# Splitting a slot's score and value matmuls into two interleaved halves in a graph attention kernel

**Profiler page.** The page is one execution under the profiler, slowest core; times in us unless marked ns, Lnnn a source line. Parts: engine busy times, 40 slices in busy tenths (PEclk is TensorE's granted clock), DMA queues, the critical chain, the costliest instruction groups (busy, mean ns, idle before and its releaser), DMA issues.

```text
span 806.7 us, 16991 instructions
## 1 busy us (share of the span) xinstructions
PE 795.6 (99%) x5214; PEld 719.2 (89%) x5214; DVE 645.6 (80%) x1382; ACT 339.1 (42%) x594; POOL 251.7 (31%) x295
## 2 busy tenths in 40 slices
PE   8999999999999999999999999999999999999997
PEld 7987899999999999999999999989999999999986
DVE  4777877888888878888887878888887878888876
ACT  3442533344444443444444333444444433444442
POOL 0004133333232333333322333333323333332321
PEclk9999999999999999999999999999999999999999
DMA  8302687887879798787878798787878898787863
GB/s 230 97 31 53 187 251 226 247 246 215 234 207 247 203 255 251 220 239 207 238 213 236 215 260 238 226 237 212 227 226 222 233 250 241 223 232 220 245 171 86
DMA packets 153686, 171.37 MB, mean 212 GB/s; under 512 B 46913, under 2 KB 129473, under 8 KB 153665
## 3 DMA queue, kind: packets, MB, share of 16 engines
q1 hardware_dynamic: 153664, 171.11, 75.9%
HBM read 101.32 MB, written 69.73 MB: 212 GB/s over the span
## 4 chain that ended last, share of the span: by engine, by line
PE 96%; DVE 2%; issue 1%; ACT 0%; POOL 0%; POOLq 0%; DVEq 0%
PE ps L504 32%; PE ps L505 31%; PE ps L506 31%; PE ps L526 1%; DVE turned L936 1%; PE ps L518 0%; DVE score L905 0%; PE ps L620 0%; PE ps L563 0%; PE ps L593 0%; ACT score L729 0%; DVE pt_lo L943 0%; DVE xs_lo L837 0%; ACT xs_hi L689 0%; DVE wq_t L841 0%
## 5 line engine op out<-in xcount | busy, mean ns | idle before, releaser
L444 POOL TENSOR_SCALAR score<-adj_in 128x1024 f32<-128x1024 uint8 x128 | 135.2, 1056 | 508.0 <-DVE pt_lo L943 400.9
L740 ACT ACTIVATE pt_hi<-score 128x512 fp32r<-128x512 f32 x250 | 157.7, 631 | 322.0 <-PE ps L506 313.8
L504 PE MATMUL ps<-val,pt_hi 128*128 128x256 f32 x1024 | 285.5, 279 | 1.1 <-DVE pt_lo L943 0.8
L505 PE MATMUL ps<-val,pt_hi 128*128 128x256 f32 x1024 | 282.9, 276 | 0.0
L506 PE MATMUL ps<-val,pt_lo 128*128 128x256 f32 x1024 | 282.9, 276 | 0.0
L905 DVE CUSTOM_DVE_ANT_0 score<-ps,score 128x512 f32<-128x512 f32 x256 | 173.8, 680 | 84.5 <-PE ps L506 82.4
L504 PEld LDWEIGHTS ps<-val,pt_hi 128*128 128x128 f32 x1024 | 192.3, 188 | 13.5 <-DVE pt_lo L943 3.1
L505 PEld LDWEIGHTS ps<-val,pt_hi 128*128 128x128 f32 x1024 | 192.3, 188 | 11.4
L506 PE MATMUL ps<-kt_hi,mt_lo 128*128 128x512 f32 x512 | 202.4, 395 | 0.0
L505 PE MATMUL ps<-kt_lo,mt_hi 128*128 128x512 f32 x512 | 202.4, 395 | 0.0
L504 PE MATMUL ps<-kt_hi,mt_hi 128*128 128x512 f32 x512 | 201.6, 394 | 0.0
(11 more groups left out here) (98 smaller groups left out, 577.6 us busy)
## 6 DMA issues: line engine op xcount, KB each, us to landing
spare<-turned SPq DMA_DIRECT2D x125, 512.0 KB, 4.3
score<-spare SPq DMA_DIRECT2D x500, 128.0 KB, 3.8
adj_in<-in_adj_dram SPq DMA_DIRECT2D x64, 256.0 KB, 3.5
x_in<-in_x_dram SPq DMA_DIRECT2D x8, 512.0 KB, 4.0
m_in<-in_L_gnn_masked_x_dram SPq DMA_DIRECT2D x64, 64.0 KB, 2.9
fin_in<-in_L_gnn_masked_x_dram SPq DMA_DIRECT2D x32, 128.0 KB, 2.1
fin_in<-in_x_dram SPq DMA_DIRECT2D x32, 128.0 KB, 4.5
out_dram<-y SPq DMA_DIRECT2D x32, 128.0 KB, 3.5
```

What stands on the lines that cost most here:

```text
L444: gp.tensor_scalar(score[par][:, cols], adj_in[:, cols], -1.0, MASKED, ALU.add, ALU.mult).then_inc(bias_ready, 1)
L504: pe.matmul(o, w_hi, m_hi, start=start, stop=False, skip_group_check=True)
L505: pe.matmul(o, w_hi, m_lo, start=False, stop=False, skip_group_check=True)
L740: act.activation(by_squares(pt_hi[g % 2][:]), transposed(i, par, g, by_tensor_engine(i, par, g)), ACT.Copy).then_inc(pt_hi_ready, 1)
```

**Starting point.**

| | before |
|---|---|
| time, median of 3 runs | 809.13 us (808.17 to 809.39) |
| the profiled execution's own time | 808.54 us |
| its span | 806.7 us |
| PE busy | 795.6 us (99%), 5214 matmuls |
| DVE busy | 645.6 us (80%) |
| ACT busy | 339.1 us (42%) |
| POOL busy | 251.7 us (31%) |
| DMA | 171.37 MB, 212 GB/s |
| chain that ended last | PE 96%, DVE 2%, issue 1% |
| DVE idle ahead of the mask (L905) | 84.5 us, 82.4 us of it ended by PE L506 |
| DVE idle ahead of the turn (L936) | 21.0 us, ended by ACT L729 |
| mean granted clock of TensorE | 0.999 |

**Reference program.**

```python
lQ = masked_x @ Wlq;  lK = x @ Wlk;  lV = x @ Wlv + blv
gQ = masked_x @ Wgq;  gK = x_bar @ Wgk;  gV = x_bar @ Wgv + bgv    # x_bar: mean row of x
es = masked_x @ Wes;  eV = masked_x @ Wev + bev
local_scores = jnp.where(adj_matrix, lQ @ lK.T * scale, -1e9)
global_scores = gQ @ gK.T * scale
max_score = max(local_scores over the row, global_scores, es)
le, ge, ee = exp(local_scores - max_score), exp(global_scores - max_score), exp(es - max_score)
denom = sum(le) + ge + ee
res = le / denom @ lV + ge / denom * gV + ee / denom * eV
out = layernorm(x + maximum(res, masked_x))
```

**Modification.** The scores of a slot are cut into their two inner chunks (three matmuls each) and the values into two halves of two chunks (six matmuls each). Where a slot has both, it runs scores of chunk 0, first half of the values, scores of chunk 1, second half of the values. Waits stand ahead of the first half, signals behind the second. Only TensorE's program changes.

```diff
--- before.py
+++ after.py
@@ -595,19 +595,21 @@
                     last.then_inc(prep_pe, 1)
 
 
-            def scores(i, par, j):
+            def scores(i, par, j, parts_of_d):
                 s = 2 * BLOCKS * i + BLOCKS * par + j
-                if j == 0:
-                    pe.wait_ge(mt_split, 2 * i + par + 1)
-                if isinstance(i, int) and i == 0 and par == 0:
-                    pe.wait_ge(k_split, j + 1)
-                at_least(pe, s_masked, s + 1 - S_BANKS)
-                for cc in range(C):
+                if 0 in parts_of_d:
+                    if j == 0:
+                        pe.wait_ge(mt_split, 2 * i + par + 1)
+                    if isinstance(i, int) and i == 0 and par == 0:
+                        pe.wait_ge(k_split, j + 1)
+                    at_least(pe, s_masked, s + 1 - S_BANKS)
+                for cc in parts_of_d:
                     block_keys = slice(j * KEYS, (j + 1) * KEYS)
                     last = three_passes(ps[:, S_BANK + j % S_BANKS, :], mt_hi[par][:, cc, :],
                                         mt_lo[par][:, cc, :], kt_hi[:, cc, block_keys],
                                         kt_lo[:, cc, block_keys], cc == 0, cc == C - 1)
-                last.then_inc(s_ready, 1)
+                if C - 1 in parts_of_d:
+                    last.then_inc(s_ready, 1)
 
             def transpose_weights(i, par, g):
                 u = 2 * BLOCKS * i + BLOCKS * par + g
@@ -622,21 +624,23 @@
                                         ident[:])
                 last.then_inc(t_ready, 1)
 
-            def weigh_values(i, par, g):
+            def weigh_values(i, par, g, chunks):
                 u = 2 * BLOCKS * i + BLOCKS * par + g
-                pe.wait_ge(pt_ready, u + 1)
-                if g == 0:
-                    at_least(pe, o_used, 2 * i + par)
+                if 0 in chunks:
+                    pe.wait_ge(pt_ready, u + 1)
+                    if g == 0:
+                        at_least(pe, o_used, 2 * i + par)
                 joined = is_last(i, par) and g >= JOINED
                 opens = g == (JOINED if joined else 0)
                 closes = g == (JOINED if is_last(i, par) and not joined else BLOCKS) - 1
-                for k in range(SUB):
+                for k in chunks:
                     chunk = key_block(i, par, g) * SUB + k
                     w = slice(k * P, (k + 1) * P)
                     o = ps[:, J_BANK if joined else O_BANK + par, 0:D]
                     last = three_passes(o, pt_hi[g % 2][:, w], pt_lo[g % 2][:, w], val[:, chunk, 0:D],
                                         val[:, chunk, D:2 * D], opens and k == 0, closes and k == SUB - 1)
-                last.then_inc(pv_done, 1)
+                if SUB - 1 in chunks:
+                    last.then_inc(pv_done, 1)
 
             def self_values(i, par):
 
@@ -650,15 +654,19 @@
                 last.then_inc(e_ready, 1)
 
             def slot(i, par, j):
-                if exists(i):
-                    scores(i, par, j)
+                vi, vpar, vg = behind(i, par, j, VALUE_LAG)
+                if exists(i) and exists(vi):
+                    for n in range(C):
+                        scores(i, par, j, (n,))
+                        weigh_values(vi, vpar, vg, range(n * SUB // C, (n + 1) * SUB // C))
+                elif exists(i):
+                    scores(i, par, j, range(C))
                 ti, tpar, g = behind(i, par, j, SPLIT_LAG)
                 by_pe = exists(ti) and by_tensor_engine(ti, tpar, g)
                 if by_pe and not (is_first(ti, tpar) and g > 0):
                     transpose_weights(ti, tpar, g)
-                vi, vpar, vg = behind(i, par, j, VALUE_LAG)
-                if exists(vi):
-                    weigh_values(vi, vpar, vg)
+                if exists(vi) and not exists(i):
+                    weigh_values(vi, vpar, vg, range(SUB))
                 if by_pe and is_first(ti, tpar) and g > 0:
                     transpose_weights(ti, tpar, g)
                 if isinstance(i, int) and i == 0 and par == 0:
```

**Forecast.** The prediction took TensorE to bound the kernel. Waits of 2.7 us per tile over 30.25 tiles gave +83 us, less about 1 us for cheaper switches; it stated 889 us, range 855 to 908.

**Outcome.** Slower: a run takes 11.4% more time than it did.

The changed kernel took 900.63 us (median of 4 runs, 900.27 to 902.93) against 809.23 us before (median of 4 runs): ratio 1.1136, 95% interval 1.1121 to 1.1151, so 91.4 us slower. The profiled execution has a span of 898.5 us at a mean granted clock of 0.999, the same clock as before.

The account below looks back on a forecast made before the run.

Parts of the forecast that it names:

- TensorE as the bound: In a steady slot TensorE never idles: 1.39 us of scores and 1.37 us of values make 2.76 us.
- the two shifts of 0.69 us: In each slot scores end 0.69 us later, first values start 0.69 us earlier: 1.38 us against 1.1 us of lead.
- The loop: Low weights, values, second scores, handoff, mask: 3.17 us round against a slot of 2.76, or +0.41 us a step.
- Slot 2 and four further steps: Values of slot 2 end about 0.4 us more late; four steps between values of slots 2 and 6 add 1.64 us.
- Slot 1, from the later row maximum: A tile's last mask, exponentials and turn slip, delaying slot 0's low weights; values of slot 1 end 0.69 us late.
- The changes between scores and values: On TensorE, a first score matmul after values takes 0.22 instead of 0.23 us: about 1 us less in all.
- the prediction's other outcome: If VectorE's low weights stayed ahead in every slot, only the cheaper switches would act: about 808 us.

**Why the prediction was right, and which terms were off.**

**Main cause.** Cutting the slot in halves makes the scores end 0.69 us later and the first values start 0.69 us earlier. The values need the low part of the weights ("low weights" here), which VectorE computes behind the mask of the scores in slots 1 to 5, so the low weights came too late for the values. Since the values now stand ahead of the second scores, a loop closed: low weights, six values, three scores, mask, low weights. It takes 3.26 us round where a slot of TensorE's own work takes 2.78. With nothing changed but VectorE's order (low weights ahead of the mask in all slots) the changed kernel took 833.95 us instead of 900.63, and with a loop of 3.14 us built into the uncut kernel, by signalling the scores at the eleventh value matmul, that kernel took 880.19 us instead of 809.25.

**TensorE as the bound, and the two shifts of 0.69 us: right.** Before, it started a matmul every 0.11 to 0.24 us without a gap, in slots of 2.76 us, while the low weights ended 1.1 us ahead of their use. A margin of 1.1 us does not survive a sum of shifts of 1.38 us.

**The loop: right in its links, somewhat small in its length.** The prediction gave a step 3.17 us; from first values to first values the trace has 3.26, 3.23, 3.26 and 3.25 us in slots 2 to 6. Nearly all that is missing stands in one link, from the start of the low weights to the first value: 0.65 us in the sum, 0.74 in the trace (410.40 to 411.14). The prediction took its start, 87.36, from the chain of waits of the kernel before. There the piece of the low weights begins only where that of the mask ends, 0.09 us after the instruction's own start, while the mask's length of 0.61 us was taken between two starts of instructions. In the timelines of the same trace this link is 0.74 us as well:

```profile
87.27 0.69 DVE L943 TENSOR_TENSOR pt_lo<-ps,pt_hi 128x512 fp32r<-128x512 f32 x1
...
88.01 0.39 PE L504 MATMUL ps<-val,pt_hi 128*128 128x256 f32 x1 [0.69 <-DVE pt_lo L943]
88.24 0.29 PE L505 MATMUL ps<-val,pt_hi 128*128 128x256 f32 x1
```

With 0.09 us more, the sum is 3.26. The restart behind a wait was in it already: the first value's record lasts 0.39 us instead of 0.28 and the second value starts 0.22 or 0.23 us behind it, in both kernels. Weight loads of the changed kernel show where TensorE loses this:

```profile
411.14 0.19 PEld L504 LDWEIGHTS ps<-val,pt_hi 128*128 128x128 f32 x1 [0.54 <-DVE pt_lo L951]
411.24 0.19 PEld L505 LDWEIGHTS ps<-val,pt_hi 128*128 128x128 f32 x1
...
411.84 0.19 PEld L504 LDWEIGHTS ps<-kt_hi,mt_hi 128*128 128x128 f32 x1
```

In a running stream the load begins one matmul ahead: that of the score matmul of 411.95 begins at 411.84. The load that waited begins at 411.14, together with its own matmul. The Trainium skill, "TensorE: Matmul & The Clock Gate", section "Step-by-step: what each phase is for", says that the load of the next weights is pulled ahead of matmuls in flight while the matmuls themselves stay in program order. The trace agrees: no score passed the waiting values, and the waiting load had no lead, 0 us against 0.11.

**Slot 2 and four further steps: right in kind, small in sum.** The prediction had about 0.4 us for slot 2 and 1.64 us for four steps behind it, 2.04 together. Slots 2 to 6 lost 0.39, 0.47, 0.45, 0.49 and 0.46 us over 2.78 us (3.49 in slot 6), 2.26 us together. The four steps are what was small: from first values to first values they add 1.96 us to the 2.76 us per slot of before, not 1.64.

**Slot 1, from the later row maximum: right, and close in part by luck.** The prediction had the last scores of a tile delay maximum, exponential, turn and with them the low weights of slot 0, by 0.69 us; slot 1 lost 0.63. The link that was 0.09 us too short belongs in this term too. It was made up for by the tile that the prediction read: there the low weights of slot 0 stood 3.74 us behind the tile's last mask (388.94 to 392.68), in the tile of the changed kernel 3.65 (403.62 to 407.27); both spacings alternate from tile to tile in either kernel.

```profile
388.94 0.69 DVE L905 CUSTOM_DVE_ANT_0 score<-ps,score 128x512 f32<-128x512 f32 x1 [0.79 <-PE ps L506]
```

```profile
403.62 0.69 DVE L913 CUSTOM_DVE_ANT_0 score<-ps,score 128x512 f32<-128x512 f32 x1 [1.37 <-PE ps L506]
```

That the delay comes by this path is shown: in the changed kernel with low weights ahead of the mask everywhere, moving the weights of slot 0 also ahead of exponential and turn brought the time from 833.95 to 814.33 us.

**The changes between scores and values: wrong in sign.** The prediction took 1 us off, because one score matmul behind values had taken 0.22 instead of 0.23 us. They cost about 5 us. With the halves rotated, so that the low weights came in time (three scores, second half of the earlier block's values, three scores, first half of the next), the kernel took 814.77 us against 809.25. With the halves in the order of the changed kernel and all low weights moved ahead, it took 814.33 us, without a wait, against 809.0. Slots take 2.78 us instead of 2.76, in 242 slots. A difference of 0.01 us on one row was too coarse to give a sign. For the same reason the prediction's other outcome, about 808 us if the low weights stayed ahead in every slot, is some 6 us short of these 814 us; with them ahead of the mask alone, and those of slot 0 still behind the turn, it was 833.95 us.

**The sum.** The prediction's terms give 2.73 us per tile, 83 us less 1, and so 891 us; the 889 us that it states is 2 us below its own sum. The trace has 3.04 us per tile and the runs +91.4 us. Of the 10 us between 891 and 900.63, the steps' length is about +7 (0.22 us in 30.25 tiles), the changes' sign 5 to 6 and slot 1 about -2.

**VectorE's order as the lever.** The Trainium skill, "TensorE: Matmul & The Clock Gate", section "Architectural detail: the array is 16× 32×32, not 1× 128×128", calls ScalarE and VectorE strict FIFO. The trace agrees: in the changed kernel VectorE sat idle for 0.80 us ahead of the mask of 413.04, with the low weights behind it, though ScalarE's high weights are all that these need, and those had ended at 411.01. Swapping mask and low weights in slots 1 to 5 gave 66.7 us.

**What to carry to other kernels.**

When an interleaving makes one product later and another operand's use earlier, add both shifts and compare the sum with the margin of the engine between them. Then go round the loop: if the early wait stands ahead of the work that the other engine waits for, the loss comes again in every slot, and its size is the loop's length less the slot's. Take all starts of such a sum from one view. An engine that works in order should take first what the bounding engine needs next; here that order won back 66.7 of the 91.4 us lost. Placing the values later, in the rotated halves, won back 85.9 us with nothing changed on VectorE. No interleaving tried here beat the uncut kernel's 809 us.

**What the runs showed of the hardware that was not expected.**

Alternating six 256-column and three 512-column matmuls took 2.78 us per slot against 2.76 for twelve and six, in the two kernels in which next to no wait was left (814.77 and 814.33 us). In the changed kernel the six values of a half take 0.68 to 0.71 us from first start to the next score, where twelve in a row take 1.37. Why the shorter runs are slower was not tried.

A restart behind a wait cost TensorE about 0.1 us more than the wait itself (0.22 us between the first two value matmuls instead of 0.12). The trace of the kernel before had it too (88.01 to 88.24), so the forecast of the loop contained it.
